# The router of a mixture-of-experts block: its steps moved ahead of other VectorE work, its gates transposed one quarter earlier

**Trace summary.** The page is one execution under the profiler, slowest core; times in us unless marked ns, Lnnn a source line. Parts: engine busy times, 40 slices in busy tenths (PEclk is TensorE's granted clock), DMA queues, the critical chain, the costliest instruction groups (busy, mean ns, idle before and its releaser), DMA issues. The chain is left out here.

```text
span 3904.1 us, 62883 instructions
## 1 busy us (share of the span) xinstructions
PE 3759.5 (96%) x21986; PEld 2699.3 (69%) x21986; DVE 2823.8 (72%) x3688; ACT 2575.6 (66%) x2790; POOL 110.2 (3%) x61
## 2 busy tenths in 40 slices
PE   7999996799999999999999999999999999999986
PEld 6888885566666666666666666666666666666655
DVE  7776765777777777777777777777777777777732
ACT  4454442577777777777777777777777777777750
POOL 1211110000000000000000000000000000000000
PEclk9999997899999999999999999999999999999998
DMA  6645443545444544445555555454454555555418
GB/s 213 197 144 162 145 152 89 119 108 107 107 107 107 107 107 107 107 108 109 110 110 110 110 109 108 107 107 107 107 107 107 110 110 110 109 108 109 106 42 261
DMA packets 289742, 465.28 MB, mean 119 GB/s; under 512 B 66516, under 2 KB 155378, under 8 KB 279290
## 3 DMA queue, kind: packets, MB, share of 16 engines
q1 hardware_dynamic: 281210, 455.79, 50.0%
q10 hardware_dynamic: 8448, 8.39, 0.6%
HBM read 179.49 MB, written 82.18 MB: 67 GB/s over the span
## 5 line engine op out<-in xcount | busy, mean ns | idle before, releaser
L806 ACT ACTIVATE sb_probs<-ps_attention 128x1024 f32<-128x1024 f32 x2048 | 1970.6, 1028 | 800.4 <-PE ps_attention L854 730.6
L854 PE MATMUL ps_attention<-sb_qa,sb_ka 128*128 128x512 f32 x4096 | 1302.7, 399 | 5.9 <-DMA sb_qb<-sb_shift_lo 5.9
L854 PE MATMUL ps_attention<-sb_qb,sb_kb 114*128 114x512 f32 x4096 | 1289.4, 396 | 0.0
L854 PEld LDWEIGHTS ps_attention<-sb_qa,sb_ka 128*128 128x128 f32 x4096 | 767.0, 190 | 281.9 <-issue 112.8
L866 PE MATMUL ps_attention<-sb_probs,sb_v_ones 128*32 128x512 f32 x8192 | 916.2, 593 | 0.0
L854 PEld LDWEIGHTS ps_attention<-sb_qb,sb_kb 114*128 114x128 f32 x4096 | 776.2, 189 | 180.9
L866 PEld LDWEIGHTS ps_attention<-sb_probs,sb_v_ones 128*32 128x32 f32 x8192 | 355.0, 110 | 450.6 <-issue 271.8
L965 DVE COPY sb_q_own<-ps_attention 128x512 f32<-128x512 f32 x128 | 88.0, 688 | 249.7 <-PE ps_attention L881 249.7
L1071 DVE RECIPROCAL sb_o_sum<-sb_o_sum 128x512 f32<-128x512 f32 x64 | 214.6, 3353 | 2.2
L284 ACT ACTIVATE sb_hid<-ps_tokens,sb_b_sb 128x512 f32<-128x512 f32 x144 | 99.3, 690 | 112.5 <-PE ps_tokens L348 109.8
L348 PE MATMUL ps_tokens<-sb_xt_hi,sb_w_hi 128*128 128x512 f32 x416 | 166.7, 401 | 5.5 <-DVE sb_xt_lo L463 2.4
(11 more groups left out here) (132 smaller groups left out, 4288.5 us busy)
## 6 DMA issues: line engine op xcount, KB each, us to landing
sb_ka<-sb_k_high SPq DMA_DIRECT2D x256, 256.0 KB, 4.3
sb_gate_b<-GS SPq DMA_DIRECT2D x32, 1024.0 KB, 6.3
sb_qa<-sb_q_high SPq DMA_DIRECT2D x128, 256.0 KB, 3.6
sb_qa<-sb_q_low SPq DMA_DIRECT2D x128, 256.0 KB, 4.7
sb_qb<-sb_q_high SPq DMA_DIRECT2D x128, 256.0 KB, 5.3
sb_kb<-sb_k_low SPq DMA_DIRECT2D x128, 256.0 KB, 5.3
sb_q_src<-QS SPq DMA_DIRECT2D x128, 128.0 KB, 5.5
sb_k_src<-KS SPq DMA_DIRECT2D x128, 128.0 KB, 2.5
```

The costliest lines, as they stand in the source:

```text
L806: act.activation(probs[:, tb % GROUP, half * HALF:(half + 1) * HALF], ps_s[:, BUF[k], :], ACT.Exp, scale=0.125).then_inc(exp_done, 1)
L854: mm = pe.matmul(ps_s[:, BUF[k], c * 512:(c + 1) * 512], rows[K][s][0:depth, tb * P:(tb + 1) * P], rows[Q][s][0:depth, at:at + 512], start ...
```

**Timings so far.**

| what | value |
|---|---|
| time, median of 3 runs | 3914.12 us (3910.41 to 3915.77) |
| profiled execution, its own time | 3905.92 us |
| its span in the profile | 3904.1 us |
| PE (TensorE matmul) busy | 3759.5 us (96%) |
| DVE (VectorE) busy | 2823.8 us (72%) |
| ACT (ScalarE) busy | 2575.6 us (66%) |
| POOL (GpSimd) busy | 110.2 us (3%) |
| PE busy from 400 to 500 us, in the tokens stage | 96.13 us of 100, granted clock 1.00 |

**Task.**

```python
xn = layernorm(x)                                   # x: 4 x 2048 x 256
q, k, v = xn @ Wq.T + bq, xn @ Wk.T + bk, xn @ Wv.T + bv
...
logits = xn @ routing_W.T + expert_bias             # 8 experts
activation = sqrt(softplus(logits))
top_vals, top_idx = top_k(activation, 2)
combine = sum(one_hot(top_idx, 8) * top_vals[..., None], axis=-2)
hdn = silu(einsum('nd,edh->enh', xn, rW1) + rb1)    # h = 128 for each expert
routed = einsum('ne,end->nd', combine, einsum('enh,ehd->end', hdn, rW2) + rb2)
shared = silu(xn @ sW1 + sb1) @ sW2 + sb2
out = x + attention(q, k, v) @ Wo.T + bo + shared + routed
```

**Modification.** On VectorE, of the three low parts of the hidden layer that stood in one block ahead of the router's second step, one stays ahead of it, one goes behind the reciprocal, and one behind the softplus. The low parts of q and k go behind the softplus (0 and 1) and behind the gates (2 and 3), and so do the means of the next tile. On ScalarE the logarithm goes ahead of the rounding of q/k part 2. On TensorE the gates are turned behind the bias matmul of the third quarter, no longer of the fourth. Since the split gates of tile t are then written while the fourth quarter of tile t-1 has yet to read its own, gate_s gets two buffers. The raw weights lose their own buffer: they are loaded into gate_b and hid, which are unused at that time. In the first tile the order differs a little, as the diff shows.

```diff
@@ -86,13 +86,14 @@
         gate_r = sb("gate_r", [GB, TOK], F32R)
-        gate_s = sb("gate_s", [P, TOK], F32R)
+        gate_s = sb("gate_s", [P, 2, TOK], F32R)
-        w_raw = sb("w_raw", [P, EC, WCOLS])
+        w_raw = [gate_b[:, :, :].rearrange("p e t -> p (e t)")[:, NX * E:NX * E + EC * W1_COL].rearrange("p (c n) -> p c n", c=EC),
+                 hid[:, :, :].rearrange("p r t -> p (r t)")[:, 0:EC * NX * FH].rearrange("p (c n) -> p c n", c=EC)]
...
@@ -160,7 +161,7 @@
                 for part, (lo, hi) in enumerate(W_PARTS):
-                    sp.dma_start(w_raw[:, :, lo:hi], a["wcat"].rearrange("(c p) n -> p c n", p=P)[:, :, lo:hi]).then_inc(w_in[part], 16)
+                    sp.dma_start(w_raw[part], a["wcat"].rearrange("(c p) n -> p c n", p=P)[:, :, lo:hi]).then_inc(w_in[part], 16)
...
@@ -220,7 +221,7 @@
                 pool.memset(gate[:, :, :], 1.0)
-                pool.memset(gate_s[:, :].bitcast(F32), 0.0)
+                pool.memset(gate_s[:, :, :].bitcast(F32), 0.0)
...
@@ -258,7 +259,7 @@
                     for c in range(EC):
-                        last = act.activation(a["w_hi"][:, c, lo:hi], w_raw[:, c, lo:hi], ACT.Copy)
+                        last = act.activation(a["w_hi"][:, c, lo:hi], w_raw[part][:, c, :], ACT.Copy)
...
@@ -298,15 +299,16 @@
                         act.preload_act_table_set(LN_SET)
                         act.wait_ge(router_step, t * ROUTER_STEPS + 1)
                         act.activation(ex[:, :, :], absl[:, :, :], ACT.Exp, scale=-1.0).then_inc(exp_ready, 1)
-                        round_qk(t, 2)
                         act.wait_ge(router_step, t * ROUTER_STEPS + 2)
                         act.activation(logs[:, :, :], one_ex[:, :, :], ACT.Ln).then_inc(log_ready, 1)
+                        round_qk(t, 2)
                         round_qk(t, 3)
                         act.preload_act_table_set(SILU_SET)
                         if not (first and j == 0):
                             copy_gate_t(t)
                         if first and j == 0:
                             act.wait_ge(late_in, LATE_IN)
+                            act.wait_ge(w_lo_ready, 2)
                         silu(t, j, 0)
                         round_hid(t, j, 0)
...
@@ -355,13 +357,13 @@
-                def bias(t, s):
+                def bias(t, j, s):
 
                     if s == 0:
                         pe.wait_ge(gate_s_ready, t + 1)
                     if s % 2 == 0:
                         wait(pe, y_ready, 2 * t - 1 + s // 2)
-                    pe.matmul(ps_y[:, s // 2, (s % 2) * E:(s % 2 + 1) * E], gate_s[:, s * P:(s + 1) * P], a["b2_split"][:, :],
+                    pe.matmul(ps_y[:, s // 2, (s % 2) * E:(s % 2 + 1) * E], gate_s[:, j % 2, s * P:(s + 1) * P], a["b2_split"][:, :],
                               start=True, stop=False)
...
@@ -412,8 +414,8 @@
                             pe.wait_ge(w_lo_ready, 3)
                         if not start:
                             for s in range(SUB):
-                                bias(t - 1, s)
-                                if s == SUB - 1:
+                                bias(t - 1, j - 1, s)
+                                if s == SUB // 2:
                                     turn_gate(t)
                                 second_layer(t - 1, s)
...
@@ -487,7 +489,7 @@
                     dve.wait_ge(gate_t_out, t + 1)
                     dve.tensor_copy(gate_r[:, :], ps_v[0:GB, 0, :]).then_inc(gate_r_ready, 1)
                     dve.wait_ge(gate_r_ready, t + 1)
-                    dve.scalar_tensor_tensor(out=gate_s[0:GB, :], in0=gate_r[:, :].bitcast(F32), scalar=a["low_gate"][:, 0:1],
+                    dve.scalar_tensor_tensor(out=gate_s[0:GB, j % 2, :], in0=gate_r[:, :].bitcast(F32), scalar=a["low_gate"][:, 0:1],
                                              in1=ps_v[0:GB, 0, :], op0=ALU.mult, op1=ALU.add).then_inc(gate_s_ready, 1)
...
@@ -552,26 +554,26 @@
                         step(dve.scalar_tensor_tensor(out=absl[:, :, :], in0=logit[:, :, :], scalar=-1.0, in1=logit[:, :, :],
                                                       op0=ALU.mult, op1=ALU.max))
                         if not (first and j == 0):
-                            for e in range(NX - LATE_LOWS, NX):
-                                low_hid(t - 1, j - 1, e)
-                        low_qk(t, 0)
-                        low_qk(t, 1)
+                            low_hid(t - 1, j - 1, NX - 3)
                         dve.wait_ge(exp_ready, t + 1)
                         step(dve.tensor_scalar(one_ex[:, :, :], ex[:, :, :], 1.0, None, ALU.add))
                         step(dve.scalar_tensor_tensor(out=lost[:, :, :], in0=one_ex[:, :, :], scalar=-1.0, in1=ex[:, :, :],
                                                       op0=ALU.add, op1=ALU.subtract))
                         dve.reciprocal(inv[:, :, :], one_ex[:, :, :])
-                        low_qk(t, 2)
+                        if not (first and j == 0):
+                            low_hid(t - 1, j - 1, NX - 2)
                         step(dve.tensor_scalar(soft[:, :, :], logit[:, :, :], 0.0, None, ALU.max))
                         step(dve.tensor_tensor(lost[:, :, :], lost[:, :, :], inv[:, :, :], ALU.mult))
                         dve.wait_ge(log_ready, t + 1)
                         step(dve.tensor_tensor(log_soft[:, :, :], logs[:, :, :], lost[:, :, :], ALU.subtract))
                         dve.tensor_tensor(softplus[:, :, :], log_soft[:, :, :], soft[:, :, :], ALU.add).then_inc(soft_ready, 1)
-                        low_qk(t, 3)
-                        if more:
-                            dve.wait_ge(x_in[(j + 1) % 4], (b + (j + 1) // 4) * 16 + 16)
-                            means(t + 1, j + 1, (j + 1) % 4)
+                        if not (first and j == 0):
+                            low_hid(t - 1, j - 1, NX - 1)
+                        low_qk(t, 0)
+                        low_qk(t, 1)
                         if first and j == 0:
+                            low_qk(t, 2)
+                            low_qk(t, 3)
                             split_w2()
 
                         dve.wait_ge(active_ready, t + 1)
@@ -588,16 +590,24 @@
                             last_gate = dve.scalar_tensor_tensor(out=gate_parts[:, :, r, 0:NE], in0=rank[:, :, :], scalar=2.0, in1=active[:, :, :],
                                                                  op0=ALU.is_lt, op1=ALU.mult)
                         last_gate.then_inc(gate_ready, 1)
+                        if not (first and j == 0):
+                            low_qk(t, 2)
+                            low_qk(t, 3)
+                        if more:
+                            dve.wait_ge(x_in[(j + 1) % 4], (b + (j + 1) // 4) * 16 + 16)
+                            means(t + 1, j + 1, (j + 1) % 4)
+                        if not (first and j == 0):
+                            take_y(t - 1, (j - 1) % 4, 0)
+                            split_gate(t, j)
                         if first:
                             dve.wait_ge(xt_ready, t + 1)
                             split_hel(j)
                             dve.wait_ge(hel_split_ready, j + 1)
                         if more:
                             normalise(t + 1, j + 1, (j + 1) % 4)
-                        if not (first and j == 0):
-                            take_y(t - 1, (j - 1) % 4, 0)
-                        split_gate(t, j)
-                        if not (first and j == 0):
+                        if first and j == 0:
+                            split_gate(t, j)
+                        else:
                             take_y(t - 1, (j - 1) % 4, 1)
                         low_hid(t, j, 0)
                         for e in range(1, 4):
```

More of the change, by code:

```diff
@@ L437, in _ @@
                 for s in range(SUB):
-                    bias(T - 1, s)
+                    bias(T - 1, TILES - 1, s)
                     second_layer(T - 1, s)
@@ L507, in low_w @@
                     for c in range(EC):
-                        last = dve.tensor_tensor(a["w_lo"][:, c, lo:hi], w_raw[:, c, lo:hi], a["w_hi"][:, c, lo:hi].bitcast(F32), ALU.subtract)
+                        last = dve.tensor_tensor(a["w_lo"][:, c, lo:hi], w_raw[part][:, c, :], a["w_hi"][:, c, lo:hi].bitcast(F32), ALU.subtract)
                     last.then_inc(w_lo_ready, 1)
```

**Predicted.** TensorE was taken to set the tokens stage's time, waiting repeatedly only for the gates' turn. Asking 3.37 us sooner for gates 2.5 us sooner adds 0.87 us over 15 tiles: 3914 + 13 = 3927 us, range 3915 to 3936 (8 in 10).

**Effect.** New time over old: 1.0092, so slower.

The changed kernel took 3948.22 us, the median of 4 runs (3946.95 to 3949.97), against 3912.26 us for the kernel before in the same comparison (3909.39 to 3915.77): a ratio of 1.0092, 95% interval 1.008 to 1.0104. The profiled execution took 3949.97 us, with a span of 3948.2 us. It is slower, as forecast, but by 36 us and not by 13.

A forecast was written before the change was run, and what follows sets the result against it.

The forecast's parts named there:

- The forecast of 13 us: TensorE's wait at the gates' turn: 0.87 us longer in each of 15 tiles, +13 us in all.
- The term for the chain: Router's chain on VectorE: second step starts 2.5 us sooner, so softplus, GpSimd's work and gates all move by 2.5 us.
- the term behind it: GpSimd's work behind the softplus: stays at 5.43 us, and what is pushed behind the softplus fits under it.
- the forecast 0.87: Wait at the turn in one tile: grows from 1.33 to about 2.2 us, by 3.37 - 2.5 = 0.87 us.
- The first tile: Turns its gates elsewhere and gains nothing lasting, since the next transposes wait behind it; left out of the 15 tiles counted.
- Low parts, means and the broadcast gates have slack: VectorE's moved work and the broadcast gates: slack before TensorE needs them, so no time was added for them.
- The strongest way to the other side: Router chain shortens by more than the quarter, 22.9 us of waits almost vanish, about 3895 us; faster by over 0.2%: 0.12.

**Why the prediction was right in direction and wrong in size.**

**The direction was right, and so was its reason.** The change asks for the gates one quarter of the second layer sooner (3.37 us) and makes them ready by less than that, so TensorE waits longer: 38.2 us over 16 tiles, where it waited 22.9 us. With the turn put back to the fourth quarter and all else of the change kept, the kernel took 3910.05 us, as the kernel before within the uncertainty; with only the earlier turn it took 3993.72 us. The main cause of the 36 us is the earlier turn, by the idle time that it opens on TensorE: 15.3 us of added wait, and 18.2 us by which the matmuls behind it ran slower at a granted clock of 0.50.

**The step that failed: an idle microsecond was priced as one microsecond.** The forecast of 13 us counted only the wait. In the 15 tiles behind the first, the wait was 2.4 to 2.9 us where it had been 1.2 to 1.7, and behind 12 of these 15 waits the granted clock of TensorE stood at 0.50 for about 3.4 us. The 35 matmuls behind the wait (eight that transpose the gates and 27 of the second layer) then took 5.66 to 5.79 us instead of 4.23. That is 18.2 us over the twelve tiles, more than the added waits themselves. With the wait filled by 17 matmuls that nobody reads, the clock stayed at 1.00 and the kernel took 3928.56 us, 19.7 us less, although it computes more and its gates come no sooner. The kernel before had shown a sign: its first tile waited 2.74 us, the granted clock stood at 0.50 behind it, and the turn took 1.91 us where the others took 1.15. It was a sign and no rule: the kernel with only the earlier turn had the same wait of 2.74 us in its first tile, but the turn behind it ran at 1.00 and took 1.16 us, and the clock stood at 0.50 only from 2.3 us behind the turn's start, for 6.8 us.

**The term for the chain was right to 0.05 us; the term behind it was not.** The router's softplus was to end 2.5 us sooner, and it ended 2.97 instead of 5.52 us behind the last logits. GpSimd's square root was taken as unchanged at 5.43 us, but it took 5.81 us in a tile. So the gates gained about 2.17 us, the wait grew by about 1.2 us a tile and not by the forecast 0.87, and that is some 5 us of the total. The cause is a VectorE subtraction of two SBUF operands that the change puts beside the square root: moved ahead of the softplus, it left the square root at 5.43 us. One such instruction of 0.69 us cost the square root 0.38 us here; by what mechanism is not shown.

**The first tile was not free.** It was to gain nothing lasting, and it lost a little. Its wait at the turn fell from 2.74 to 0.28 us, but the normalised tokens of the next tile, behind the moved means, made TensorE wait 4.82 us where it had waited 1.43, and a wait for the low parts of q and k grew from 0.85 to 2.00 us.

**"Low parts, means and the broadcast gates have slack" held only because of the longer waits.** With the turn put back, TensorE's wait at the turn was gone, but it waited 13.1 us in 14 tiles for VectorE to take the next logits. The stores of q and k stand in one queue ahead of the gates' store; they start 4.4 us behind the logits in the new order instead of 3.0, and the broadcast was issued 8.3 us behind the turn instead of 5.3 (medians). VectorE waited 79.2 us for it where it had waited 30.5. With q's low part 0 alone moved ahead again TensorE's wait fell to 7.7 us and the time to 3901.7 us, the only version that clearly beat the kernel before (ratio 0.9975, interval 0.9965 to 0.9985). But the broadcast came only 0.3 us sooner, and only 3.1 of the 8.35 us gained by this lie in the tokens stage; the rest is not explained. Moving low parts 2 and 3 ahead instead changed nothing that can be measured (3908.11 us). That the rest of the wait hangs on both together is argued from the order of the stores and was not run.

**The strongest way to the other side did not come.** It was that the 22.9 us of waits shrink to almost nothing. They do so only with the later turn, and even then no time was gained (3910.05 us) before q's low part 0 was moved ahead again as well.

**What to carry to other kernels.**

When the consumer of a value is moved ahead by a step, compare that step with what the producer's chain gains, in one tile of the timeline; if the consumer moves further, it waits for the difference (here 3.37 us against about 2.17, and the wait grew by about 1.2 us a tile). Price a longer wait of TensorE at the wait plus what the granted clock loses behind it (here 18.2 us over 12 tiles, or 1.5 us each, behind waits of 2.4 to 2.9 us), and look in the old trace for any wait of the new length: the slices behind it hint at the price, though one such wait decides little: of the 15 waits of 2.4 to 2.9 us here, three were followed by no fall. Before an operation is moved behind another, look at what hangs on it in a shared queue, here the stores of q and k ahead of the gates' store.

**What the runs showed of the hardware.**

- In the kernel before, waits of TensorE of 1.22 to 1.67 us left the granted clock at 1.00 behind the turn in all 15 steady tiles. In the changed kernel, waits of 2.4 to 2.9 us were followed by 0.50 for 3.4 us in 12 of 15 tiles; the three without a fall had waited 2.63, 2.62 and 2.42 us, so the length alone did not decide. Nor did a shorter wait always leave the clock at 1.00: with the turn put back and q's low part 0 ahead, one wait of 1.75 us for the logits (to 241.79 us) was followed by 0.50 from 242.3 to 245.7 us. With only the earlier turn, the clock fell to 0.50 within all 15 waits of 4.57 to 5.02 us, for 3.4 or 6.8 us, and the 35 matmuls from the turn on took 2.2 us more a tile.
- Filling the waits of 2.4 to 2.9 us with 17 matmuls each, whose results are dropped, left the clock at 1.00 behind the turn in all 15 steady tiles and was worth 19.7 us of 3948.
- GpSimd's power function on 128x32 elements took 5.43 us in the kernel before, and 5.81 us in the 15 steady tiles of the changed kernel, with one two-operand VectorE subtraction on SBUF of 0.69 us beside it.
